# The sixth input block of a down projection: low part stacked under the high part, 17 products a tile in place of 18

## The edit

In the sixth block only rows 0 to 47 carry inputs. VectorE now writes the low part of that block's rows 0 to 63 into rows 64 to 127 of its high part, and the host lays the 48 weight rows of the block out a second time from row 64 on. One product with the high weights then gives high x high and low x high together; the product with the low weights also gives low x low, which the kernel before left out. These two products come last.

```
+LAST = (FT - 1) * P
...
-                    c = slice(lo * P, hi * P)
-                    ve.tensor_tensor(hlo[:, c], B[4 + n][:, 0:(hi - lo) * P], hhi[:, c].bitcast(F32), ALU.subtract).then_inc(hlo_done[n], 1)
+                    c = slice(lo * P, min(hi * P, LAST))
+                    last = ve.tensor_tensor(hlo[:, c], B[4 + n][:, 0:c.stop - c.start], hhi[:, c].bitcast(F32), ALU.subtract)
+                    if n:
+                        c = slice(LAST, LAST + P)
+                        last = ve.tensor_tensor(hhi[P // 2:P, c], B[4 + n][0:P // 2, P:2 * P], hhi[0:P // 2, c].bitcast(F32), ALU.subtract)
+                    last.then_inc(hlo_done[n], 1)
...
-                split3(B[7][:, 0:D], hhi, hlo, mlp_hi, mlp_lo, D, FT, lambda k: bass.ds(base + k * D, D), wait_low).then_inc(dn_ready, 1)
+                split3(B[7][:, 0:D], hhi, hlo, mlp_hi, mlp_lo, D, FT - 1, lambda k: bass.ds(base + k * D, D), wait_low, end=False)
+                product(B[7][:, 0:D], [(hhi[:, LAST:LAST + P], w[:, bass.ds(base + (FT - 1) * D, D)]) for w in (mlp_hi, mlp_lo)],
+                        start=False).then_inc(dn_ready, 1)
...
         padded[:FF] = v[f"{L1}{e}_down"]
+        padded[LAST + P // 2:FF + P // 2] = padded[LAST:FF]
```

## What the kernel has to compute

```
mi = rms_norm(hidden_states, ln_post_attn_w)
v_out = jax.nn.silu(mi @ v_gate) * (mi @ v_up) @ v_down     # gate, up: 256 x 688, down: 688 x 256
l_out = jax.nn.silu(mi @ l_gate) * (mi @ l_up) @ l_down
hidden_states = hidden_states + jnp.where(vm, v_out, l_out)
```

## Where the time went without the edit

| | |
|---|---|
| time, median of 3 runs | 935.19 us (932.49 to 935.46) |
| the profiled execution: time, span | 934.68 us, 932.8 us |
| busy: TensorE matmul, VectorE, GpSimd, ScalarE | 845.2, 626.3, 496.3, 490.1 us |
| mean granted TensorE clock | 0.972 of full speed |
| 728 to 928 us: VectorE waits for TensorE ahead of `hid` (L1039) | 39.8 us in 44 waits, longest 1.3 |
| 728 to 928 us: ScalarE waits for TensorE ahead of `hhi` (L736) | 64.9 us in 29 waits |
| 728 to 928 us: TensorE matmul waits for ScalarE | 0.9 us, once |

### Profiler output for the unedited kernel

The page is one execution under the profiler, slowest core; times in us unless marked ns, Lnnn a source line. Parts: engine busy times, 40 slices in busy tenths (PEclk is TensorE's granted clock), DMA queues, the critical chain, the costliest instruction groups (busy, mean ns, idle before and its releaser), DMA issues.

```text
span 932.8 us, 22960 instructions
## 1 busy us (share of the span) xinstructions
PE 845.2 (91%) x7263; PEld 699.5 (75%) x7264; DVE 626.3 (67%) x1427; ACT 490.1 (53%) x1429; POOL 496.3 (53%) x1040
## 2 busy tenths in 40 slices
PE   4699999999999999999999999999759999999994
PEld 3477777777776777776777776777449999999994
DVE  4677777777777787877777777777524545554552
ACT  4356556666556665566666566665434434343431
POOL 2345555545555446555455555455335666666662
PEclk9789999999999999999999999999959999999998
DMA  6001111000111000111010110010001111111110
GB/s 210 24 24 30 30 34 52 28 28 28 28 45 41 28 28 28 28 51 34 28 28 28 28 57 28 28 28 7 13 23 30 35 39 39 35 38 39 39 39 17
DMA packets 29497, 33.86 MB, mean 36 GB/s; under 512 B 5440, under 2 KB 26882, under 8 KB 29474
## 3 DMA queue, kind: packets, MB, share of 16 engines
q1 hardware_dynamic: 25250, 25.01, 8.9%
q0 software_dynamic: 4224, 8.56, 3.0%
HBM read 25.14 MB, written 8.55 MB: 36 GB/s over the span
## 4 chain that ended last, share of the span: by engine, by line
PE 70%; DVE 12%; issue 7%; ACT 5%; POOL 4%; DMA 1%; SPq 1%; POOLq 0%; ACTq 0%; DVEq 0%
PE bank L1075 43%; PE bank L1082 9%; DVE vbd L914 4%; PE bank L1221 4%; PE bank L1205 4%; POOL kself L448 3%; PE bank L1269 2%; DVE mx L843 2%; ACT probs2T L561 2%; DVE bank L845 2%; PE bank L1202 2%; DVE x1lo L895 1%; PE bank L1142 1%; PE bank L1059 1%; PE bank L1124 1%
## 5 line engine op out<-in xcount | busy, mean ns | idle before, releaser
L393 POOL TENSOR_TENSOR v<-ss,eps 128x1 f32<-128x1 f32 x129 | 24.2, 187 | 246.9 <-ACT junk L566 241.1
L843 DVE TENSOR_REDUCE mx<-bank 128x8 f32<-128x512 f32 x128 | 87.8, 686 | 28.6 <-PE bank L1269 21.4
L845 DVE TENSOR_TENSOR bank<-bank,mx 128x512 f32<-128x512 f32 x128 | 89.5, 700 | 4.4
L1082 PE MATMUL bank<-cst,probs 128*128 128x128 f32 x512 | 82.0, 284 | 8.3 <-ACT probs L630 5.7
L1075 PE MATMUL bank<-mlp_hi,dense_hi 128*128 x264 | 87.5, 334 | 1.3 <-DVE dense_lo L1019 1.1
L1075 PE MATMUL bank<-qkv_hi,x1hi 128*128 128x512 f32 x192 | 86.8, 452 | 0.0
L1075 PE MATMUL bank<-mlp_lo,dense_hi 128*128 x264 | 84.1, 321 | 0.0
L387 POOL TENSOR_TENSOR tick<-nhalf 1x1 f32<-1x1 f32 x261 | 48.0, 184 | 65.0 <-DVE probs L1025 42.2
L395 POOL TENSOR_TENSOR rstd<-v,nhalf 128x1 f32<-128x1 f32 x129 | 72.2, 560 | 10.1
L1075 PE MATMUL bank<-qkv_lo,x1hi 128*128 128x512 f32 x192 | 77.5, 404 | 0.0
L1082 PEld LDWEIGHTS bank<-cst,probs 128*128 128x128 f32 x512 | 58.0, 143 | 25.8 <-issue 11.9
(11 more groups left out here) (220 smaller groups left out, 2504.0 us busy)
## 6 DMA issues: line engine op xcount, KB each, us to landing
xcT<-in_xcT SPq DMA_DIRECT2D x32, 192.0 KB, 2.4
mlp_raw<-in_mlp_w SPq DMA_DIRECT2D x32, 134.0 KB, 2.4
xin<-in_x SPq DMA_DIRECT2D x32, 128.0 KB, 2.1
h_rows<-h SPq DMA_DIRECT2D x32, 128.0 KB, 2.1
cin<-in_ctx SPq DMA_DIRECT2D x32, 64.0 KB, 2.5
mlp_lo<-in_qkv_w SPq DMA_DIRECT2D x2, 768.0 KB, 7.5
mlp_lo<-in_l_w SPq DMA_DIRECT2D x1, 640.0 KB, 4.6
kself<-h_rows,gi POOLq DMA_INDIRECT x33, 2.9
```

The costliest lines, as they stand in the source:

```text
L843: ve.tensor_reduce(ms, s3, AX.X, ALU.max).then_inc(m_done[h], 1)
L845: ve.tensor_tensor(s3, s3, ms.unsqueeze(2).to_broadcast([P, HH, SEQ]), ALU.subtract).then_inc(done[h], 1)
L1082: last = te.transpose(dst[:, t * P:(t + 1) * P], src[:, t * P:(t + 1) * P], ident)
```

## Forecast, written ahead of the run

The prediction took TensorE to set the pace in the MLP's 33 tiles, everybody else waiting for it. Taking 33 x 0.12 = 4.0 us off 935.2 us, with VectorE's added work hidden, gave 931.2 us, between 929.2 and 934.4.

## Timing with the edit

The edit hardly moved the run time (-0.32%).

The changed kernel takes 931.47 us (median of 7 runs, 930.71 to 931.82) against 934.65 us for the kernel before (7 runs, 932.49 to 935.46): 3.18 us less. The ratio is 0.9968, with a 95% interval of 0.9958 to 0.9978.

A forecast was written before the change was run, and what follows sets the result against it.

The forecast's parts named there:

- the 0.3% to which the forecast gave its largest chance: Whole kernel: faster by over 0.3%, chance 0.75; within 0.3% had 0.20, slower by over 0.3% had 0.05.
- A product costs 0.12 us, its distance to the next, not the 0.28 us of its record: MLP down projections on TensorE: products start 0.12 us apart (834.95, 835.07), so one removed saves 0.12 us a tile.
- 33 x 0.12 = 4.0 us, all of it on the path: 33 MLP tiles: one of 18 down-projection products goes in each, 4.0 us in all on TensorE, 0.42% of 935.2 us.
- The low part comes 0.22 us later and no wait arises from it: VectorE in each MLP tile: splitting the low part delays it about 0.22 us, with no new stall.
- The last tile keeps about 0.57 us of room: Last MLP tile: of 1.03 us between low part and first low product, about 0.57 us stay.
- VectorE has room, over 3 us in a middle tile: Middle MLP tile: low part done at 831.64, TensorE still on high products at 835.07, over 3 us later.
- The way to the other side: Every MLP tile: later low part delays TensorE, paying 0.22 and saving 0.12 us, 938.5 us; slower by over 0.3% had 0.05.

## Looking back

### Why the prediction was right, and where its sum was off

The main cause of the gain is one product fewer on TensorE, the engine that sets the pace. Between the kernels with 18 and with 17 products the MLP's tile goes from 6.81 to 6.69 us on TensorE; 30 tiles go from 204.20 to 200.71 us. With the product alone taken out, VectorE and weights as before, the 30 tiles take 200.60 us; with an 18th product put into the changed kernel the time is 934.42 us, and the tile 6.81 us again.

That the time came out only 0.27 us from the forecast of 931.2 us is in part luck. The forecast took 4.0 us off the 935.2 that three runs of the kernel before gave. Over seven runs that kernel takes 934.65 us, 0.5 less, and this hides most of the 0.8 us by which the gain of 3.18 fell short of 4.0. In the 21 runs beside the experiments it took 933.43 us, so its median alone moves by over a microsecond from one set of runs to another. The gain of 0.32% is also only just beyond the 0.3% to which the forecast gave its largest chance, with an interval of 0.22% to 0.42%.

- **A product costs 0.12 us, its distance to the next, not the 0.28 us of its record.** Right: 3.49 / 30 = 0.116 us a tile, and 0.120 in the kernel that only leaves the product out (204.20 less 200.60 us). The Trainium skill, in "TensorE: Matmul & The Clock Gate", section "Back-to-back issue gap", gives N / 2.4 + 2.5 ns as the gap of an isolated product on a warm array, which for 256 columns is an estimate of 109 ns. It adds that streams with a weight load for each product, as this one, depart from that formula. The trace shows 120 ns, and the measurement decides: by the formula 33 products would be an estimate of 3.6 us, by the trace's step 4.0.

- **33 x 0.12 = 4.0 us, all of it on the path.** The term was right for the tiles and too large for the total: 3.81 us appear where down projections run, and the measured times differ by 3.18 us. The sum took all else to stay as it was, but in the two profiled executions 0.91 us came back elsewhere: 0.26 us ahead of the MLP and 0.65 from there to the first down projection. The latter is the first tile, 7.48 us before and 8.17 after, where TensorE's granted clock, 0.66 over 690 to 700 us before and 0.57 after, rose later: the step from product to product fell from 0.29 to 0.16 us at 696.7 us before and at 698.4 after. The change does not touch that tile, as no down projection runs in it. Over the six kernels profiled it took 7.48 and 8.29 us with 18 products, 8.17, 8.16 and 7.45 with 17, and 8.08 with 12, in no order of the products. The MLP began between 689.86 and 691.32 us. So over these profiles, one of each kernel, the first tile's length varies by 0.84 us and its start by 1.46, a quarter and nearly half of the gain. The Trainium skill, in "TensorE: Matmul & The Clock Gate", section "Part 1: The HAM clock gate", says that the point at which the clock rises varies between runs; the six durations of the first tile fit that. That this makes up the whole distance between 3.81 and 3.18 us was not shown: the profiles are single executions, and the interval of the ratio runs from 2.1 to 3.9 us.

- **The low part comes 0.22 us later and no wait arises from it.** The added work was a little smaller, 281 + 284 - 415 = 150 ns, mostly because the shifted 64x128 subtraction took 284 ns and not the 347 of the operation that it was priced by. At most 0.1 us in 30 tiles is paid for it: with VectorE's part put back to the old form the tile is as long as with the new one, 6.69 us.

- **The last tile keeps about 0.57 us of room.** Right: the low part ends 0.60 us ahead of the first product that reads it.

- **VectorE has room, over 3 us in a middle tile.** This step failed as a measure of the room, though not for the change. With two more such subtractions a tile on VectorE, about 0.56 us, every second tile in the loop was 0.12 to 0.25 us longer, and 30 tiles 2.2 us. The low part was still ready 3.0 us ahead of the first product that reads it (830.21 and 833.22 us), so the distance to that product does not measure the room. What TensorE waited for there is open.

- **The way to the other side** (the later low part reaching TensorE through the gate results in every tile, 938.5 us) did not come about: TensorE's waits for data in the MLP are those of before, 0.9 us ahead of the last down projection among them.

### What to carry to other kernels

Where one engine is busy without a gap through a stage, price an instruction removed from it by the distance between starts in that stage and multiply by the count. Expect that much in the stage (here 3.8 of 4.0 us); the total is less certain. For effects of a few tenths of a per cent read the period of the steady part in the trace beside the total: here the parts of the kernel that the change does not touch moved by 0.9 us, and once hid most of a cost of 2.2 us. When two operands are folded into one full-height product, look at the period of the tile to see whether the engine that prepares it has time: being ready 3 us ahead of the product was not enough in the kernel with two more operations.

### What the runs showed of the hardware beyond that

With 12 products a tile in place of 18, and the wait for the low part moved ahead of them, the six left out were worth 17.7 us, not 23.8. In the loop each second tile had about 0.90 us from the start of the hidden values' transposes to the next gate product, the others 0.57. With two more operations a tile on VectorE the same place showed 0.68 to 0.80 us against 0.57. In both kernels the long gap stood where TensorE's loop, two tiles long, begins a new turn, and the tiles behind the loop had 0.57 us again, with the same work on VectorE. This points to the turn of the loop, when the wait for the low part is released late or has no products of the down projection ahead of it. Loading code does not explain it: from 715 to 900 us the kernel with 12 products shows four packets on its instruction queues, against 13 long gaps. The cause was not isolated, by a longer loop body for instance, and stays an inference. In two tiles that follow each other, the kernel before has 0.57 us in both (836.16 to 836.73, 842.96 to 843.53), and the changed kernel too (834.77 to 835.34, 841.46 to 842.03), but for one turn with 0.66 us.
